# Normalisations joined to three feed-forward layers by halves of tokens, one round of statistics in the head, and loads issued in other stages

### What is the reference?

```python
x = x + _L0_attn_ref(_layernorm(x), ...)     # rotary attention, its own layernorms of q and kv inputs
x = x + _L0_ffn_ref(_layernorm(x), W1, W2, W3)   # silu(x W1) * (x W3), Hadamard transform, W2
x = x + _L1_attn_ref(_layernorm(x), ...)
x = x + _L1_ffn_ref(_layernorm(x), ...)      # the same product, two of each four kept, w_down
x = x + _L2_attn_ref(_layernorm(x), W, b)    # recurrence
x = x + _L2_ffn_ref(_layernorm(x), ...)      # mixture of experts
x = x + _L3_attn_ref(_layernorm(x), ...)
x = x + _L3_ffn_ref(_layernorm(x), ...)      # ternary weights, rms_norm of the hidden row

def _layernorm(x, axis=-1, eps=1e-05):
    m = jnp.mean(x, axis=axis, keepdims=True)
    v = jnp.var(x, axis=axis, keepdims=True)
    return (x - m) / jnp.sqrt(v + eps)
```

### What does the change do?

1. **The head.** The first block is gone. x comes in four transfers of two tiles, each with its own semaphore, issued in n0's block; the constants are set there too. n0 has one round of statistics: the root is of (1 + 1e-5) times the variance plus 1e-10, which is what both normalisations together divide by, and the length of a row is worked out from the variance with a reciprocal. Of its 24 other transfers n0's block keeps 11, among them all that its own engines and the rotary stage's matmuls read; the other 13 (gains of the later norm, the output weights, Hadamard matrix, feed-forward layer 0 and the second attention) are issued in the rotary stage. The table and the bias get semaphores of their own, on which VectorE waits in the rotary stage. GpSimd fills v_all before it waits for the constants.
2. **Three feed-forward layers.** n1, n3 and n7 are no blocks any more. A class HalfNorm does their work inside f0, f1 and f3: all statistics, then half 0 is normalised, turned and split, unit 0 is computed, and half 1 is turned behind unit 0 on TensorE, written by ScalarE behind unit 0's silu and by VectorE behind unit 0's product. The transposes use the second place of the projection's PSUM (the only one in f3). ScalarE loads its table for the root at the start as before; the table for the silu it now loads between the upper part of half 0 and the odd tiles of half 1.
3. **Side work and transfers.** GpSimd's split of the second attention's weights in f0 waits for eight products (`hs` of 8). The two transfers that clear the experts' slots are issued in f1's block, not in n3's.

The diff, cut to its core:

```diff
-            for r in range(rounds):
-                a = m.x if r == 0 else xn
...
+                    if arrived is not None:
+                        dve.wait_ge(arrived[i], 16)
...
-                dve.wait_ge(stats, 2 * T)
-                n = signal(dve.tensor_tensor(length[:], mv[:, :, 0], mv[:, :, 0], ALU.mult))
...
+                n = signal(dve.tensor_scalar(length[:], mv[:, :, 1], 1e-5, None, ALU.add))
...
+                n = signal(dve.reciprocal(length[:], length[:]))
...
+                dve.tensor_tensor(length[:], length[:], mv[:, :, 1], ALU.mult).then_inc(std_ready, 1)
...
+                    if twice:
+                        act.activation(std[:, pair], mv[:, pair, 1], ACT.Sqrt, bias=m.eps10[:], scale=1.0 + 1e-5)\
...
+            dve.wait_ge(*table_ready)
...
+            dve.wait_ge(*bias_ready)
...
+        @block.sync
+        def _(sp):
+            for dst, src, s in loads:
+                sp.dma_start(dst, src, allow_slow_non_contiguous=True).then_inc(s, 16)
...
+    def statistics(self, dve, m, half):
+        for t in self.tiles(half):
+            dve.bn_stats(self.st[:, t, :], m.x[:, t, :]).then_inc(self.sums, 1)
+        for t in self.tiles(half):
+            dve.wait_ge(self.sums, t + 1)
+            dve.bn_aggr(self.mv[:, t, :], self.st[:, t, :]).then_inc(self.stats, 1)
+
+    def roots(self, act, m, half):
+        for q in self.pairs(half):
+            pair = slice(2 * q, 2 * q + 2)
+            act.wait_ge(self.stats, 2 * q + 2)
+            act.activation(self.std[:, pair], self.mv[:, pair, 1], ACT.Sqrt, bias=m.eps5[:]).then_inc(self.std_s, 1)
+
+    def even(self, dve, m, half):
+        for q in self.pairs(half):
+            pair = slice(2 * q, 2 * q + 2)
+            t = 2 * q
+            dve.wait_ge(self.std_s, q + 1)
+            dve.reciprocal(self.rstd[:, pair], self.std[:, pair]).then_inc(self.inv, 1)
+            dve.wait_ge(self.inv, q + 1)
+            dve.scalar_tensor_tensor(out=self.shift[:, q:q + 1], in0=self.mv[:, t + 1, 0:1], scalar=-1.0,
+                                     in1=self.rstd[:, t + 1:t + 2], op0=ALU.mult, op1=ALU.mult).then_inc(self.shift_s, 1)
+            dve.tensor_scalar(self.xn[:, t, :], m.x[:, t, :], self.mv[:, t, 0:1], self.rstd[:, t:t + 1],
+                              ALU.subtract, ALU.mult).then_inc(self.xn_v, 1)
+
+    def odd(self, act, m, half):
+        for q in self.pairs(half):
+            t = 2 * q + 1
+            act.wait_ge(self.shift_s, q + 1)
+            act.activation(self.xn[:, t, :], m.x[:, t, :], ACT.Identity, bias=self.shift[:, q:q + 1],
+                           scale=self.rstd[:, t:t + 1]).then_inc(self.xn_a, 1)
+
+    def turn(self, pe, m, half):
+        if half:
+            pe.wait_ge(self.ready, KD)
+        for j, t in enumerate(self.tiles(half)):
+            if t % 2:
+                pe.wait_ge(self.xn_a, t // 2 + 1)
+            else:
+                pe.wait_ge(self.xn_v, t // 2 + 1)
+            for k in range(KD):
+                ins = pe.transpose(self.room[:, k, j * P:j * P + P], self.xn[:, t, k * P:k * P + P], m.ident[:])
+        ins.then_inc(self.turned, 1)
+
+    def high(self, act, m, half):
+        act.wait_ge(self.turned, half + 1)
+        for k in range(KD):
+            act.activation(m.xp[0][:, k, half * CH:half * CH + CH], self.room[:, k, :], ACT.Copy).then_inc(self.high_s, 1)
+
+    def low(self, dve, m, half):
+        for k in range(KD):
+            cols = slice(half * CH, half * CH + CH)
+            dve.wait_ge(self.high_s, half * KD + k + 1)
+            dve.tensor_tensor(m.xp[1][:, k, cols], self.room[:, k, :], m.xp[0][:, k, cols].bitcast(F32), ALU.subtract)\
+               .then_inc(self.ready, 1)
...
+                nm.turn(pe, m, 0)
...
+                    if f == 0:
+                        pe.wait_ge(nm.ready, KD * (c + 1))
...
                     ins.then_inc(gu, 1)
+                    if n == 0:
+                        nm.turn(pe, m, 1)
...
+                act.activation(nm.warm[:], m.eps5[:], ACT.Sqrt, bias=m.eps5[:])
+                if raw:
                     act.wait_ge(*ready(p, buf, True))
-                    for f in range(ft if sets > 1 else 2):
-                        high(p, buf, f)
+                    high(p, buf, 0)
+                nm.roots(act, m, 0)
+                nm.odd(act, m, 0)
+                nm.roots(act, m, 1)
+                if raw:
+                    high(p, buf, 1)
+                nm.high(act, m, 0)
+                act.activation(nm.warm[:], m.eps5[:], ACT.Silu)
+                nm.odd(act, m, 1)
...
                     act.activation(sg[:, n % 2, :], ps_g[:, n % 2, :], ACT.Silu).then_inc(sgs, 1)
+                    if n == 0:
+                        nm.high(act, m, 1)
...
-                if raw and is_first:
-                    for f in range(ft if sets > 1 else 2):
-                        low(p, buf, f)
+                nm.statistics(dve, m, 0)
+                nm.statistics(dve, m, 1)
+                nm.even(dve, m, 0)
+                if raw:
+                    low(p, buf, 0)
+                nm.low(dve, m, 0)
+                if raw:
+                    low(p, buf, 1)
+                nm.even(dve, m, 1)
...
                     dve.tensor_tensor(hpart[:, n % HS, 1, :], h[:, n % 2, :], hpart[:, n % HS, 0, :].bitcast(F32),
                                       ALU.subtract).then_inc(hp, 1)
+                    if n == 0:
+                        nm.low(dve, m, 1)
...
             def _(pool):
+                pool.wait_ge(hs, ft)
                 side_work(pool)
...
+            nm.turn(pe, m, 0)
...
+            act.activation(nm.warm[:], m.eps5[:], ACT.Sqrt, bias=m.eps5[:])
             act.wait_ge(*ready)
             high(0)
+            nm.roots(act, m, 0)
+            nm.odd(act, m, 0)
+            nm.roots(act, m, 1)
             high(1)
+            nm.high(act, m, 0)
+            act.activation(nm.warm[:], m.eps5[:], ACT.Silu)
+            nm.odd(act, m, 1)
...
+            nm.statistics(dve, m, 0)
+            nm.statistics(dve, m, 1)
+            nm.even(dve, m, 0)
             low(0)
+            nm.low(dve, m, 0)
             low(1)
+            nm.even(dve, m, 1)
...
+                    x_rows = ap["x"].rearrange("(t p) d -> p t d", p=P)
+                    first = sum((on("x%d" % q, [(m.x[:, 2 * q:2 * q + 2, :], x_rows[:, 2 * q:2 * q + 2, :])])
+                                 for q in range(T // 2)), [])
+                    first += on("ident", [(m.ident[:], ap["c_ident"])])
                     first += on("l0", [(t[:], column(ap["L0_attn_" + n])) for t, n in
                                        ((m.qng, "qn_g"), (m.qnb, "qn_b"), (m.kng, "kvn_g"), (m.knb, "kvn_b"))])
-                    first += on("consts", [(m.had[:], ap["c_had"]), (index[:], wide(ap["c_index"])),
-                                           (cossin[:].rearrange("p t a b i -> p t (a b i)"),
+                    first += on("wa0", [(wa0[:, :, 0:D], rows(ap["L0_attn_Wq"])),
+                                        (wa0[:, :, D:3 * D], rows(ap["L0_attn_Wkv"]))])
+                    first += on("table", [(cossin[:].rearrange("p t a b i -> p t (a b i)"),
                                             ap["c_cossin"].rearrange("(t p) n -> p t n", p=P))])
-                    first += on("l0", [(l0b[:, 0:D], wide(ap["L0_attn_bq"])), (l0b[:, D:3 * D], wide(ap["L0_attn_bkv"])),
-                                       (l0b[:, 3 * D:4 * D], wide(ap["L0_attn_bo"])),
-                                       (lng[:].rearrange("p w f -> p (w f)"), ap["ln_g_rows"]),
-                                       (lnb[:].rearrange("p w f -> p (w f)"), ap["ln_b_rows"])])
-                    first += on("wa0", [(wa0[:, :, 0:D], rows(ap["L0_attn_Wq"])),
-                                        (wa0[:, :, D:3 * D], rows(ap["L0_attn_Wkv"])),
-                                        (wa0[:, :, 3 * D:], rows(ap["L0_attn_Wo"]))])
-                    first += on("a", ffn_loads(raw0, "W1T", "W3T", "W2T"))
-                    first += on("wa1", attn_weights(wa1, ("WQT", "WKT", "WVT", "WOT")))
...
+                    first += on("l0b", [(l0b[:, 0:D], wide(ap["L0_attn_bq"])), (l0b[:, D:3 * D], wide(ap["L0_attn_bkv"]))])
+                    first += on("above", [(above32[:], ap["c_above"])])
+                    then = on("ln", [(lng[:].rearrange("p w f -> p (w f)"), ap["ln_g_rows"]),
+                                     (lnb[:].rearrange("p w f -> p (w f)"), ap["ln_b_rows"]),
+                                     (l0b[:, 3 * D:4 * D], wide(ap["L0_attn_bo"]))])
+                    then += on("wo0", [(wa0[:, :, 3 * D:], rows(ap["L0_attn_Wo"]))])
+                    then += on("consts", [(m.had[:], ap["c_had"]), (index[:], wide(ap["c_index"]))])
+                    then += on("a", ffn_loads(raw0, "W1T", "W3T", "W2T"))
+                    then += on("wa1", attn_weights(wa1, ("WQT", "WKT", "WVT", "WOT")))
...
```

(9 more changed lines are left out.)

172 lines of the change are left out of this document (99 added, 73 removed).

### What did one profiled run look like?

One profiled execution on the slowest core, in us unless ns is written; L12 is line 12 of the kernel. 1 busy time (PEld: TensorE's weight loads), 2 busy tenths in 40 slices (PEclk: granted clock), 3 DMA queues, 4 the chain that ended last, 5 costly groups with the idle time before them and its releaser, 6 DMA issues. The chain is left out here.

```text
span 980.9 us, 12463 instructions
## 1 busy us (share of the span) xinstructions
PE 796.5 (81%) x4306; PEld 511.2 (52%) x4306; DVE 629.0 (64%) x1328; ACT 389.4 (40%) x660; POOL 174.7 (18%) x224
## 2 busy tenths in 40 slices
PE   1616899998499787999986997669899999658797
PEld 1514333425388663344335686555556666446676
DVE  6687978835664577789626788453156773165675
ACT  4023266674431252466764442451122222143553
POOL 1534111221200040022210000103202221100143
PEclk9858799999799997899997999778999999978899
DMA  6107320000000076200006100595201110120001
GB/s 229 63 3 227 98 65 2 2 2 1 0 1 1 16 247 205 66 2 2 2 1 124 3 1 1 199 387 190 87 11 44 49 44 33 65 92 1 1 3 41
DMA packets 49523, 63.96 MB, mean 65 GB/s; under 512 B 12502, under 2 KB 34774, under 8 KB 49462
## 3 DMA queue, kind: packets, MB, share of 16 engines
q1 hardware_dynamic: 47590, 58.05, 19.2%
q0 software_dynamic: 1872, 5.13, 1.5%
HBM read 50.30 MB, written 15.51 MB: 67 GB/s over the span
## 5 line engine op out<-in xcount | busy, mean ns | idle before, releaser
L800 DVE TENSOR_REDUCE at1mx<-at1ps_s 128x1 f32<-128x512 f32 (+3 forms) x152 | 90.4, 656 | 17.9 <-PE at1ps_s L702 10.8
L800 DVE TENSOR_REDUCE at0mx<-at0ps_s 128x1 f32<-128x512 f32 (+3 forms) x152 | 90.7, 656 | 17.4 <-PE at0ps_s L702 10.4
L780 ACT ACTIVATE at1probs<-at1ps_e 128x1024 f32<-128x1024 f32 (+3 forms) x96 | 73.8, 809 | 45.8 <-PE at1ps_e L723 45.5
L780 ACT ACTIVATE at0probs<-at0ps_e 128x1024 f32<-128x1024 f32 (+3 forms) x96 | 73.8, 809 | 45.6 <-PE at0ps_e L723 45.3
L1063 PE MATMUL f2ps<-gu_raw,f2xT_b 128*128 x184 | 82.9, 593 | 1.0 <-ACT f2xT_b L1138 1.0
L1156 ACT ACTIVATE f2sg<-f2ps 128x512 f32<-128x512 f32 x31 | 18.5, 597 | 137.2 <-PE f2ps L1063 100.9
L699 PE MATMUL at0ps_s<-ks,qs 96*128 96x512 bf16 (+3 forms) x192 | 58.1, 364 | 5.9 <-DMA ks<-scratch 4.4
L699 PE MATMUL at1ps_s<-ks,qs 96*128 96x512 bf16 (+3 forms) x192 | 56.9, 353 | 6.8 <-DMA ks<-scratch 4.6
L1232 DVE TENSOR_TENSOR f2h<-f2sg,f2ps 128x512 f32<-128x512 f32 x31 | 21.3, 686 | 60.8 <-ACT f2sg L1156 27.0
L1063 PEld LDWEIGHTS f2ps<-gu_raw,f2xT_b 128*128 128x128 f32 x184 | 34.8, 190 | 35.5 <-issue 34.4
L1283 POOL DMA_INDIRECT rows_out<-xT,f2x_in x23 | 29.0, 1259 | 127.9 <-DVE xT L1220 127.9
(11 more groups left out here) (395 smaller groups left out, 1797.8 us busy)
## 6 DMA issues: line engine op xcount, KB each, us to landing
gu_raw<-in_L_ffn_w_gate_up SPq DMA_DIRECT2D x8, 1024.0 KB, 13.0
scratch<-parts SPq DMA_DIRECT2D x8, 768.0 KB, 3.9
qs<-scratch SPq DMA_DIRECT2D x48, 128.0 KB, 2.8
ks<-scratch SPq DMA_DIRECT2D x48, 128.0 KB, 2.8
dn_raw<-in_L_ffn_w_down SPq DMA_DIRECT2D x8, 512.0 KB, 12.2
f2x_in<-slots_in SPq DMA_DIRECT2D x23, 129.0 KB, 2.1
slots_in<-in_c_empty SPq DMA_DIRECT2D x1, 2944.0 KB, 17.1
traw<-in_L_ffn_w_gate_up SPq DMA_DIRECT2D x1, 2048.0 KB, 12.3
```

The lines of the kernel that those rows point to most:

```text
L780: act.activation(probs[:, slots(v), 0:n], ps_e[:, v % SCORE_PAIRS, :, 0:n], ACT.Exp, scale=HD ** -0.5)\
L800: dve.tensor_reduce(mx[:, p % 2, lo // CH, j:j + heads, t], rows_of, AX.X, ALU.max).then_inc(s_red, 1)
```

### What were the times without the change?

| | us |
|---|---|
| three runs, median (lowest, highest) | 978.56 (976.45, 984.68) |
| the profiled execution, whole | 982.71 |
| its span, first to last instruction | 980.9 |
| first block and n0, until the first instruction of the rotary stage | 24.18 |
| n1: from 249.94 until f0 begins at 259.17 | 9.23 |
| n3: from 524.16 until f1 begins at 534.03 | 9.87 |
| n7: from 913.28 until f3 begins at 922.49 | 9.21 |
| busy in the span: PE, PEld, DVE, ACT, POOL | 796.5, 511.2, 629.0, 389.4, 174.7 |

### What did the forecast say?

Feed-forward layer 0 is bound by TensorE; gains lie where it stands still, in the head and before the layers. Head -10.5, f0 -4.8, f1 0, f3 +0.5 make -14.8: 967.9 profiled, 963.8 median, range 957.5 to 970.0.

### Did it help?

Faster: a run takes 1.4% less time than it did.

The changed kernel takes 965.27 us (median of four runs, 964.22 to 966.55) against 978.91 for the kernel before (four runs, 976.45 to 984.68): the ratio is 0.986, with a 95% interval of 0.983 to 0.989. Its profiled execution took 964.43, with a span of 962.6; that of before took 982.71, with 980.9. The change is faster by more than 1%, and the time is 1.5 above the 963.8 forecast. A later set of six runs of the same program gave 966.81 (960.44 to 969.92) and a ratio of 0.985 (0.981 to 0.990).

A forecast was written before the change was run, and what follows sets the result against it.

The forecast's parts named there:

- The head's sum, -10.5: Head: one round, no wait for SyncE, earlier start, less the row length; rotary stage begins near 13.7, not 24.18.
- The second round goes: Head: VectorE's second round of normalising, ending at 16.98 after the first at 10.77, is dropped; 6.2 saved.
- The wait for SyncE goes: Head: rotary stage no longer waits from 20.14 to 24.18 for SyncE's loads; 3.7 saved after 0.3 for changing stage.
- Rival 3: Head: x's quarters or k and v weights land late, rotary stage starts at 19, sum -9.5, 969; chance 0.08.
- rival 5: Rotary stage: the 13 loads moved beside it slow its work; 2.5 times as long gives +5, 983; chance 0.02.
- First matmul after first statistics: Start of f0, f1, f3: TensorE starts 9.05, 9.05, 8.05 after first statistics; 6.4, 2.5, 1.1 earlier.
- 4.1 of the 6.4 is GpSimd's collision alone: Start of f0: 4.1 of the earlier first matmul comes from VectorE's subtractions no longer standing beside GpSimd's two instructions.
- GpSimd's side work, cost 0: f0: moved to the end of unit 7, where VectorE has free time; cost 0, at most 4.9.
- rival 4: Middle of f0: the collision is only moved, GpSimd's 4.9 holds VectorE and so TensorE; -9.9, 968.7; chance 0.04.
- The second half: f0, f1, f3 between units 0 and 2: half 1's transposes and the chain behind them lose 1.6, 2.5, 1.6.
- f3, +0.5 forecast: f3: first matmul 1.1 earlier, second half 1.6 lost, so 0.5 slower; bounds -0.6 to +2.5.
- The table load: ScalarE, between half 0's writing and half 1's odd tiles: takes 1.28; with the skill's drain 2.66, sum 0.3 worse.

The follow-up runs named there:

- e8: The changed kernel with n0's two rounds of before, keeping x's quarters and the moved loads: 973.98 us (ratio 0.992).
- e5: The changed kernel with TensorE transposing the identity 26 and 12 times around half 0's transposes in f0, f1, f3: 959.30 us (0.976).
- e3: The kernel before plus one line: GpSimd's side work in f0 waits until h of unit 7 is written: 973.96 us (0.994).
- e2: The kernel before with the three joins alone and f0's GpSimd side work late, its head untouched: 973.05 us (0.993).
- e9: The changed kernel with both identity transposes in f0, f1, f3 and unit 2's weights written before half 1's parts: 954.42 us (0.973).
- e10: e9 with TensorE also transposing the identity in n0, n2, n4, n5 and n6: 950.39 us (0.969 against the kernel before).
- e6: The changed kernel with unit 2's weight parts written before half 1's parts of x, on ScalarE and VectorE: 960.86 us (0.979).
- e11: The changed kernel with GpSimd's side work of f0 at the start of the stage again: 966.62 us (0.987).
- e7: The changed kernel with its 13 late loads issued in n0 again, behind the first 15: 974.66 us (0.994).

### Why was the prediction right, and where not?

**The head's sum, -10.5: right at -10.3, its split wrong.** The rotary stage began at 13.92 for 13.7 forecast. But "The second round goes" with 6.2 saved and "The wait for SyncE goes" with 3.7 saved are no two prices. They come out so only when the loads go first, for while SyncE issues until 23.72 the second round is hidden beneath it. With the loads and the start changed and two rounds left (e8) the rotary stage begins at 19.15, where 24.18 - 3.7 - 0.8 makes 19.7. The single round then brings 5.2, for 6.0 forecast with the length's 0.2. The two errors nearly cancel, and the forecast rotary start hid this, because both were removed. Rival 3 (late transfers) cost 0.72 in one wait. Of rival 5 (loads beside the rotary stage) there was nothing: from the rotary stage to n1 it took 225.8 before and 225.0 after.

**First matmul after first statistics: 9.05, 9.05, 8.05 forecast, 7.86, 7.86, 7.94 measured.** The chain was right, some of its terms too long. The eight statistics and aggregations took 3.2 and not 3.9 (four aggregations end in 0.36 where I had taken 0.23 for two), the two roots took 0.47 and not 0.6, and of half 0's two writings and subtractions the second was done at 7.7 and not at 8.95. In f3, which has no weights to split, ScalarE stood still ahead of the writing, which the forecast did not have:

```profile
898.18 1.09 ACT L1364 ACTIVATE x7hi<-f3ps_o 128x512 fp32r<-128x512 f32 x2 [0.79 <-PE f3ps_o L1358]
```

It waited 0.79 for half 0's eight transposes, which took 1.97 at the low clock; the sum has no term for TensorE's turn of half 0. With the clock high (e5) f3's first matmul comes at 7.3.

**"4.1 of the 6.4 is GpSimd's collision alone": right.** e3 moved the first matmul by 4.1.

**GpSimd's side work, cost 0: right.** In the middle of f0 it holds VectorE for a moment, and TensorE not at all. Timeline of after, and the window around it:

```profile
281.43 1.47 POOL L70 CAST wp1hi<-wa 128x1536 fp32r<-128x1536 f32 x1 [65.39 <-DVE f0h L1603]
281.55 1.62 DVE L1607 CAST f0hpart<-f0h 128x512 fp32r<-128x512 f32 x1 [0.19 <-PE f0ps_o L1439]
282.98 3.56 POOL L72 TENSOR_TENSOR wp1lo<-wa,wp1hi 128x1536 fp32r<-128x1536 f32 x1
283.21 3.88 DVE L1609 TENSOR_TENSOR f0hpart<-f0h,f0hpart 128x512 fp32r<-128x512 f32 x1
```

```profile
281.00:291.00 10.00, 10.00 (x58) 8.79 (x57) 9.33 (x10) 1.20 (x2) 5.02 (x2) 1.00 0.01 2
```

Two instructions of 0.43 and 0.69 take 1.62 and 3.88, and end 0.3 and 0.6 behind the GpSimd instruction beside them. That is rival 4's mechanism, and VectorE's free time covers it, as the prediction said of it: TensorE is busy for the whole window.

**The second half.** Forecast: unit 2 of f0 5.4 after unit 1. Measured 4.2, with TensorE idle for 1.16 of it. The two numbers don't count the same: the forecast's terms (1.9, 1.1, 1.0, 1.15) reach 5.4 only from the end of unit 0, with the turn in them. So counted it was 5.0 (251.14 to 256.10), for 3.8 before: 1.2 lost. Unit 0 took 4.37 in place of 5.29, since the clock rose within it, and gave 0.9 of that back. f0's two first units and the turn took 9.33 against 9.10 before, so the step that was mis-sized is "1.6 lost" there: 0.2. The turn held TensorE for 0.8 and not 1.9. Yet the chain hardly got shorter, because it is not the one that the prediction names. VectorE in after, behind the silu of unit 0:

```profile
251.96 0.69 DVE L1603 TENSOR_TENSOR f0h<-f0sg,f0ps_u 128x512 f32<-128x512 f32 x1 [3.15 <-ACT f0sg L1521]
...
253.76 1.28 DVE L1370 TENSOR_TENSOR x1lo<-f0ps_o,x1hi 128x512 fp32r<-128x512 f32 x2
...
255.62 0.42 DVE L1562 TENSOR_TENSOR f0part_dn<-raw_dn,f0part_dn 128x256 fp32r<-128x256 f32 x1
```

From unit 0's product until unit 2's weights VectorE works without a wait, 4.1 in all. Half 1's subtraction starts when VectorE is free; ScalarE had written its first part before that. In f1 the loss was 1.75 for 2.5, and another 1.1 went in the stage's last 48 matmuls (8.61 for 7.46 before). In f3 it was 1.7 for 1.6.

**f3, +0.5 forecast, +2.7 measured.** The prediction counted to unit 2 and stopped there, because "the change touches nothing there" from the first units on. The count to unit 2 was right (-1.3 + 1.7, +0.5 before rounding). What it left out is that the clock falls in f3's middle and costs 1.6, and that 0.7 more pass behind the last transfer's issue, both in instructions that nobody had touched.

**Stages in between.** The forecast took them as unchanged. Layer 1's attention gave back 3.7 of the 18 won by then. Windows over s1 in before and in after, then over a stretch of the attention in after and in e2, which keeps the old head (same columns):

```profile
347.60:358.10 10.50, 10.40 (x45) 8.42 (x46) 7.13 (x10) 6.09 (x10) 4.75 (x4) 1.00 0.65 213
```

```profile
329.20:339.70 10.50, 10.01 (x32) 7.95 (x33) 4.62 (x7) 3.79 (x6) 2.93 (x2) 0.71 0.48 142
...
387.70:399.70 12.00, 12.00 (x50) 3.67 (x49) 5.73 (x13) 6.66 (x9) 0.00 (x0) 0.62 0.41 124
```

```profile
399.90:411.90 12.00, 11.60 (x76) 3.81 (x76) 9.44 (x19) 9.05 (x12) 0.41 (x1) 1.00 0.38 113
```

It is the granted clock again: TensorE is busy all the time and gets through 50 matmuls in 12 us, in e2 through 76. The recurrence and the MoE layer brought 4.6 in the first trace and 1.9 in the second. In the trace of before TensorE also waited 2.9 there for VectorE's addition (L1213), a wait that the trace of after does not have at that place. That the total came so near was in part luck. Within the changed parts f0 was 2.5 and f1 1.0 better than forecast and f3 2.2 worse; outside them +3.7 and -4.6 stand beside two smaller terms; and by the two profiled executions, for which the sum was made, the change is 18.3 and not 14.8. What stays open is why the clock holds over a gap of 2.32 in one kernel and falls in the other. The gap's length is the same. The low clock of the first units is not the reason, since it falls behind the gap in e5, e9 and e10 too, where they run at the high one. f1's middle shows that a join is not the reason as such: behind gaps of 2.1 to 2.2 the clock stays at 1.00 in e2, e5, e6 and e11, all joined, and falls to 0.50 within 4 us in before, where f1 stands apart, and in after and e9, where it is joined. The moment at which the gap comes differs too, and no run changes that alone.

**The table load.** It took 1.28, ended at 247.08, and the next instruction stood at 247.10. The 1.4 of draining that the Trainium skill's page "ScalarE: Activation LUTs", section "What ACT_TABLE_LOAD costs", adds does not show behind this load, nor ahead of it, where ScalarE's last instruction had ended at 245.78.

### What carries over to other kernels?

When a block ends only when all its engines are done, list each engine's end, and price an edit by the next one in the list; two edits that uncover each other have one price together and another alone. Look for VectorE instructions that are longer than usual and end with a GpSimd instruction: moving GpSimd's side work to where VectorE has slack was one line and worth 5 us in its stage. Where TensorE has to wait for a few microseconds ahead of dense matmuls, give it transposes of a constant to do: 38 of them in each of three stages won 6.0, while joining the three stages won about 1 beyond GpSimd's line (e2 973.05, e3 973.96), less than these medians can tell apart.

### What did the hardware show that was not expected?

- The granted clock fell behind gaps of 2.1 to 2.3 in some kernels and held behind gaps of the same length in others, and it repeated in the two traces of the changed kernel in all stages but two. So a stage's length can change by 1.6 (f3's middle), 3.7 (layer 1's attention) or 2.2 (router) without any edit at that place.
- Beside GpSimd, VectorE's statistics and reciprocals kept their time, while one column of two operands took 2.40 for 0.16 (e11).
- SyncE's time for one load is not a constant: the transfer of WKT was 4.86 of issuing in e7 and 5.60 in after, that of WQT 4.43 in before, where most others take 0.43 to 0.58. A load that costs nothing in the list can be the one that ends a block.
